# Attention and expert mixing on eight cores: how the first image's split queries and keys reach their rows

**Trace summary.** How to read it: one execution, slowest core, us unless ns; L and a number is a source line. 1 busy time by engine, 2 the same in 40 slices (tenths; PEclk the granted TensorE clock), 3 DMA queues, 4 the chain that set the end, 5 groups by cost and what they waited for, 6 DMA issues and landing times.

```text
span 277.5 us, 3766 instructions; the slowest of 8 cores (271.5 to 277.5 us)
## 1 busy us (share of the span) xinstructions
PE 256.9 (93%) x1308; PEld 92.8 (33%) x1308; DVE 194.9 (70%) x407; ACT 166.2 (60%) x330; POOL 57.2 (21%) x65
## 2 busy tenths in 40 slices
PE   5889719999999999999999999999999999999992
PEld 1237205423243232233232332322322422246451
DVE  5657505487978888887989898799988243627643
ACT  1188401276767778676677776677777776812430
POOL 9464007083291020040011004002000400000200
PEclk9795555699999999999999999999999999999798
DMA  5303574320046327010000001000000000000102
GB/s 149 59 0 79 146 189 102 97 74 2 1 130 176 123 57 191 17 41 1 2 0 3 5 7 35 2 0 1 4 5 18 24 2 0 0 2 0 57 0 66
DMA packets 8360, 12.95 MB, mean 47 GB/s; under 512 B 3480, under 2 KB 5400, under 8 KB 7904
## 3 DMA queue, kind: packets, MB, share of 16 engines
q1 hardware_dynamic: 8000, 12.54, 17.2%
q10 hardware_dynamic: 336, 0.11, 0.3%
HBM read 9.31 MB, written 3.19 MB: 45 GB/s over the span
## 4 chain that ended last, share of the span: by engine, by line
PE 82%; DMA 5%; DVE 4%; ACT 3%; SPq 2%; issue 1%; POOL 1%; DVEq 0%; ACTq 0%
PE ps L774 23%; PE ps L734 22%; PE ps L752 18%; PE ps L690 3%; PE ps L835 3%; DMA Qs<-q_scratch 2%; PE ps L609 2%; PE ps L597 2%; PE ps L656 2%; PE ps L667 1%; PE ps L623 1%; DMA k_scratch<-parts_all 1%; PE ps L557 1%; DVE same L1340 1%; PE ps L649 1%
## 5 line engine op out<-in xcount | busy, mean ns | idle before, releaser
L1276 DVE TENSOR_REDUCE hm<-ps 128x1 f32<-128x512 f32 x224 | 139.8, 683 | 36.5 <-PE ps L752 36.3
L1005 ACT ACTIVATE probs<-ps 128x512 f32<-128x512 f32 x256 | 132.7, 600 | 40.7 <-PE ps L734 40.6
L734 PE MATMUL ps<-Qs,Ks 111*128 111x512 bf16 x256 | 93.7, 381 | 1.0 <-ACT qkf L919 0.7
L752 PE MATMUL ps<-Ks,Qs 108*128 108x512 bf16 x224 | 86.2, 390 | 7.9 <-DMA Qs<-q_scratch 7.5
L774 PE MATMUL ps<-probs,V 128*32 128x512 f32 x512 | 68.2, 605 | 0.0
L734 PEld LDWEIGHTS ps<-Qs,Ks 111*128 111x128 bf16 x256 | 24.4, 98 | 67.7 <-ACT probs L1005 44.0
L1396 POOL TENSOR_TENSOR mparts<-mts,ones 16x128 bf16<-16x128 f32 x16 | 6.3, 392 | 147.3 <-ACT mts L926 146.7
L752 PEld LDWEIGHTS ps<-Ks,Qs 108*128 108x128 bf16 x224 | 22.3, 100 | 39.1 <-DVE hm L1276 15.0
L774 PEld LDWEIGHTS ps<-probs,V 128*32 128x32 f32 x512 | 10.1, 108 | 24.2 <-ACT probs L1005 22.7
L581 PE MATMUL ps<-Qs 12*128 12x512 f32 x32 | 14.0, 975 | 0.0
L1130 DVE CUSTOM_DVE_ANT_0 probs<-ps,probs 128x512 f32<-128x512 f32 x16 | 10.7, 691 | 4.6 <-PE ps L581 2.8
(11 more groups left out here) (125 smaller groups left out, 196.1 us busy)
## 6 DMA issues: line engine op xcount, KB each, us to landing
Ks<-k_scratch SPq DMA_DIRECT2D x12, 288.0 KB
Qs<-q_scratch SPq DMA_DIRECT2D x24, 144.0 KB
q_scratch<-parts_all SPq DMA_DIRECT2D x3, 288.0 KB, 3.0
X<-in_x SPq DMA_DIRECT2D x4, 192.0 KB, 4.6
den<-r_scratch SPq DMA_DIRECT2D x3, 256.0 KB
k_scratch<-parts_all SPq DMA_DIRECT2D x4, 144.0 KB
k_scratch<-parts_all SPq DMA_DIRECT2D x3, 192.0 KB, 2.8
out<-res SPq DMA_DIRECT2D x3, 192.0 KB, 2.1
```

Of the source, the lines that this page charges most:

```text
L734: mm = pe.matmul(ps[:, bank, n * queries:(n + 1) * queries], Ks[0:ROWS, b, g, j, kt * P:(kt + 1) * P], Qs[0:ROWS, b, half, g, j, tile * P: ...
L752: pe.matmul(ps[:, MXB + m % ROT, :], Qs[0:PAIRS, b, half, g, h, qt * P:(qt + 1) * P], Ks[0:PAIRS, b, g, h, kh * HALF:(kh + 1) * HALF], sta ...
L1005: nc.scalar.activation(probs[:, a % 2, j, :], ps[:, SCORE_BANKS[HG * a + j], :], ACT.Exp, scale=SCALE).then_inc(exp_done, 1)
L1276: nc.vector.tensor_reduce(hm[u % 2][:, h, qt, kh:kh + 1], ps[:, MXB + n % ROT, :], AX.X, ALU.max).then_inc(max_done, 1)
```

**Old kernel.**

| what | value |
|---|---|
| time, median of 3 runs | 279.06 us (278.37 to 303.09) |
| profiled execution, its own time | 279.32 us |
| its span, slowest core (all: 271.5 to 277.5) | 277.5 us |
| busy: PE / DVE / ACT / POOL | 256.9 / 194.9 / 166.2 / 57.2 us |
| chain that ended last | PE 82%, DMA 5%, DVE 4%, ACT 3%, SP's queue 2% |

**Reference program.**

```python
# x: 16 x 96 x 32 x 32 float32; 8 heads of 12 channels; 1024 positions an image
def attention(x, w_qkv, w_proj, b_proj):
    xt = x.reshape(b, c, n).transpose(0, 2, 1)
    qkv = einsum('bnc,oc->bno', xt, w_qkv).reshape(b, n, 3, 8, 12).transpose(2, 0, 3, 1, 4)
    q, k, v = qkv
    attn = softmax(einsum('bhnd,bhmd->bhnm', q, k) * 12 ** -0.5, -1)
    out = einsum('bhnm,bhmd->bhnd', attn, v).transpose(0, 2, 1, 3).reshape(b, n, c)
    return einsum('bnc,oc->bno', out, w_proj) + b_proj          # back to b, c, h, w

def mixture(x, gate_w, gate_b, w1, b1, w2, b2):                 # 4 experts of 96 hidden, top 2
    top_v, top_i = top_k(softmax(x_flat @ gate_w + gate_b, -1), 2)
    top_w = softmax(top_v, -1)                                  # per position
    present = (top_i[:, :, None] == arange(4)).any(0)           # over all positions of all images
    coef = einsum('ke,kbhw->ebhw', present, top_w.T.reshape(2, b, h, w))
    y = einsum('ebdhw,eod->ebohw', relu(einsum('bchw,edc->ebdhw', x, w1) + b1), w2) + b2
    return einsum('ebohw,ebhw->bohw', y, coef)

x = x + attention(group_norm(x, 32), ...)
x = x + mixture(group_norm(x, 32), ...)
```

**Change tried.** The parts of the first image go from `parts_all` straight into `Qs` and `Ks`, one transfer for each head (queries: each head and each of the three row blocks); the loads from DRAM stay for all the rest. The key rows of ones are written by three transfers in place of a GpSimd memset, and GpSimd clears `V` without waiting. Keys are cast, subtracted and split by halves of 512 columns. Pairs of matmuls on constants stand between the row-tiled matmuls. The projections of the second image's queries move from slots 8 to 10 to slots 13 and 15 (its keys' stay at 9 and 10), and the values' matmuls move by some slots. The second image's keys are split and stored ahead of its queries. The first maxima are placed from ScalarE's queue. `same` is made by ScalarE.

```diff
...
-SECOND = {UNIT: (0,), UNIT + 1: (1, 2), UNIT + 2: (3,)}
+SECOND_BANKS = (SC + 1, SC + 2)
+SECOND = {UNIT + 1: (0,), UNIT + 2: (1,)}
...
-        put(UNIT + i, "v", 0, i)
-        put(UNIT + 6 + 4 * i, "v", 1, i)
+        put(UNIT - 1 + i, "v", 0, i)
+        put(UNIT + 5 + 2 * i, "second", len(SECOND_BANKS) + i)
+        put(2 * UNIT + 4 + 3 * i, "v", 1, i)
...
-            def store_k_first(j):
-                sp.dma_start(k_dram[0, :, :, :, j * N:(j + 1) * N].rearrange("k g d n -> (g d) k n"),
-                             parts_all[VW * j:VW * j + UNITS * D, 1]).then_inc(k_out[0], 16)
-            def store_q_first(j):
-                sp.dma_start(q_dram[0, 0, :, :, :, j * HALF:(j + 1) * HALF].rearrange("k g d n -> (g d) k n"),
-                             parts_all[VW * j:VW * j + UNITS * D, 0, :, 0:HALF]).then_inc(q_out[0][0], 16)
+            def set_key_ones():
+                sp.wait_ge(warm_set, 2)
+                for r in range(PARTS):
+                    sp.dma_start(Ks[PAIRS + r:PAIRS + r + 1].rearrange("p b g h n -> p (b g h n)"),
+                                 warm[0:VW, P:P + HALF]).then_inc(key_ones, 16)
...
+            def load_k_first(g, k):
+                sp.wait_ge((k_hi, k_mid, k_parts)[k], HALVES)
+                for j in range(HG):
+                    r = VW * j + D * g
+                    sp.dma_start(Ks[k * PARTS * D:(k + 1) * PARTS * D, 0, g, j],
+                                 parts_all[r:r + D, 1, k].unsqueeze(1).broadcast_to([D, PARTS, N])).then_inc(k_in[0][g], 16)
+            def load_q_first(g):
+                sp.wait_ge(q_hi, 1)
+                sp.wait_ge(q_mid, 1)
+                sp.wait_ge(q_parts, 1)
+                for j in range(HG):
+                    r = VW * j + D * g
+                    for c in range(PARTS):
+                        sp.dma_start(Qs[c * PARTS * D:(c + 1) * PARTS * D, 0, 0, g, j],
+                                     parts_all[r:r + D, 0, :, 0:HALF]).then_inc(q_in[0][0][g], 16)
...
-                sp.wait_ge(k_hi, 1)
-                sp.wait_ge(k_mid, 1)
-                sp.wait_ge(k_parts, 1)
-                for j in range(HG):
-                    store_k_first(j)
-                sp.wait_ge(q_hi, 1)
-                sp.wait_ge(q_mid, 1)
-                sp.wait_ge(q_parts, 1)
-                for j in range(HG):
-                    store_q_first(j)
-                sp.wait_ge(key_ones, 1)
                 for g in (1, 0):
-                    for k in range(PARTS):
-                        load_k(0, g, k)
-                    load_q(0, 0, g)
+                    load_k_first(g, 0)
+                    load_k_first(g, 1)
+                    load_q_first(g)
+                    load_k_first(g, 2)
                 todo = {}
-                for m in range(len(MAXIMA)):
+                for m in range(1, len(MAXIMA)):
...
+                        pe.wait_ge(k0_ready, 1)
+                        pe.wait_ge(kd_ready, 1)
                         pe.wait_ge(q0_ready, 1)
-                        pe.wait_ge(kd_ready, 1)
                     if n == 1:
                         pe.wait_ge(k1_ready, 1)
-                    if n == 2:
-                        pe.wait_ge(k0_ready, 1)
                     if DIFFER_BANKS[n % RING] == MISC and n < RING:
                         pe.wait_ge(misc_out, number["mean", 1] + 1)
...
-                              k1[VW * j:VW * j + D, :], start=True, stop=True).then_inc(mx_ready, 1)
+                              k0[VW * j:VW * j + D, :], start=True, stop=True).then_inc(mx_ready, 1)
                 def project_later():
...
                     which, half = PIECES[i]
                     pe.wait_ge(xn_ready, 1)
-                    if SECOND_BANKS[i] == ACC:
-                        pe.wait_ge(max_done, SHARED)
-                    elif SECOND_BANKS[i] == LATER_BANK:
-                        pe.wait_ge(later_out, 1)
                     pe.matmul(ps[0:C, SECOND_BANKS[i], :], wqk_sb[:, which, :], xn[:, 1, half * HALF:(half + 1) * HALF],
                               start=True, stop=True).then_inc(second_mm, 1)
+                def second(i):
+                    which, half = PIECES[i]
+                    pe.wait_ge(xn_ready, 1)
+                    turn("second", i)
+                    pe.matmul(ps[0:C, MISC, :], wqk_sb[:, which, :], xn[:, 1, half * HALF:(half + 1) * HALF],
+                              start=True, stop=True).then_inc(misc_ready, 1)
                 def max_(m):
                     rows = HG * MAXIMA[m][2]
...
                 do_jobs(FIRST_MEANS)
                 keep_warm(8, MXB)
-                project_pad(0, 0, 0)
+                project_pad(1, 0, 0)
                 project_pad(1, 1, 1)
                 do_jobs(FIRST_MEANS + 2)
-                project_pad(1, 0, 2)
+                project_pad(0, 0, 2)
                 for n in range(SHARED + 2):
                     if n < SHARED:
                         difference(n)
                     if n >= 2:
                         score_half(n - 2)
+                    if n % WARM_PAIRS == 1 and RING <= n + 1 < SHARED:
+                        pe.wait_ge(raised_by, n + 1 - RING + 1)
+                        keep_warm(2, DIFFER_BANKS[(n + 1) % RING])
                 project_later()
                 pe.wait_ge(w_in, W_ALL)
+                do_jobs(UNIT - 1)
                 for slot in range(UNIT, SLOTS):
                     a = attended(slot)
                     if a == 0:
-                        pe.wait_ge(second_out, len(PIECES))
+                        pe.wait_ge(second_out, len(SECOND_BANKS))
+                        pe.wait_ge(later_out, 1)
+                        pe.wait_ge(key_ones, ONES_IN)
                     for j in range(HG):
...
-                act.wait_ge(pad_mm, 2)
+                act.wait_ge(pad_mm, 1)
+                nc.scalar.copy(k0, ps[:, PAD_BANKS[0], :]).then_inc(k0_ready, 1)
+                act.wait_ge(k0_ready, 1)
+                nc.scalar.copy(parts_all[:, 1, 0, 0:HALF], k0).then_inc(k_hi, 1)
+                act.wait_ge(kd_ready, 1)
                 nc.scalar.copy(k1, ps[:, PAD_BANKS[1], :]).then_inc(k1_ready, 1)
-                deviation(1)
-                act.wait_ge(kd_ready, 1)
-                nc.scalar.copy(k0, ps[:, PAD_BANKS[2], :]).then_inc(k0_ready, 1)
-                act.wait_ge(k0_ready, 1)
                 act.wait_ge(k1_ready, 1)
-                nc.scalar.copy(parts_all[:, 1, 0], k_first).then_inc(k_hi, 1)
+                nc.scalar.copy(parts_all[:, 1, 0, HALF:N], k1).then_inc(k_hi, 1)
+                act.wait_ge(q0_ready, 1)
+                nc.scalar.copy(parts_all[:, 0, 0, 0:HALF], q0).then_inc(q_hi, 1)
                 for n in range(SHARED):
                     raise_(n)
-                    if n == 0:
-                        act.wait_ge(q0_ready, 1)
-                        nc.scalar.copy(parts_all[:, 0, 0, 0:HALF], q0).then_inc(q_hi, 1)
-                    if n == 3:
-                        act.wait_ge(k_sub, 1)
-                        nc.scalar.copy(parts_all[:, 1, 1], k_rest).then_inc(k_mid, 1)
-                    if n == 5:
+                    if n in (0, 2):
+                        half = n // 2
+                        cols = slice(half * HALF, (half + 1) * HALF)
+                        act.wait_ge(k_sub, half + 1)
+                        nc.scalar.copy(parts_all[:, 1, 1, cols], k_rest[:, cols]).then_inc(k_mid, 1)
+                    if n == 1:
                         act.wait_ge(q_sub, 1)
                         nc.scalar.copy(parts_all[:, 0, 1, 0:HALF], q_rest).then_inc(q_mid, 1)
+                    if n == SHARED // 2:
+                        deviation(1)
                 act.wait_ge(later_mm, 1)
                 nc.scalar.copy(q_later, ps[0:C, LATER_BANK, :]).then_inc(later_out, 1)
-                act.wait_ge(gn_out, 2)
-                nc.scalar.activation(xn[:, 1, :], X[:, 1, :], ACT.Identity, bias=bi[:, 1:2],
-                                     scale=sc[:, 1:2]).then_inc(xn_ready, 1)
+                do_jobs(UNIT - 1)
...
+                    if slot == UNIT:
+                        act.wait_ge(gn_out, 2)
+                        nc.scalar.activation(xn[:, 1, :], X[:, 1, :], ACT.Identity, bias=bi[:, 1:2],
+                                             scale=sc[:, 1:2]).then_inc(xn_ready, 1)
+                    if slot == UNIT + 1:
+                        place_first_max()
                     for i in SECOND.get(slot, ()):
...
+            act.wait_ge(w_mean, 16)
+            nc.scalar.activation(same[:], gavg_sb[:], ACT.Copy, scale=float(GRP)).then_inc(same_set, 1)
...
-                dve.wait_ge(pad_mm, 1)
-                nc.vector.tensor_copy(q0, ps[:, PAD_BANKS[0], :]).then_inc(q0_ready, 1)
+                dve.wait_ge(pad_mm, 2)
+                dve.wait_ge(k0_ready, 1)
+                nc.vector.tensor_tensor(kd, ps[:, PAD_BANKS[1], :], k0, ALU.subtract).then_inc(kd_ready, 1)
                 do_jobs(FIRST_MEANS + 2)
```

(121 more changed lines are left out.)

**Outcome.** Change in run time: +3.0%.

| what | before | after |
|---|---|---|
| time, median | 279.68 us (4 runs) | 287.81 us (4 runs, 286.74 to 288.52) |
| ratio to before, 95% interval | | 1.0304 [1.0243, 1.0365] |
| profiled execution, its own time | 279.32 us | 287.53 us |
| its span, slowest core (all) | 277.5 us (271.5 to 277.5) | 285.8 us (280.8 to 285.8) |
| busy PE / DVE / ACT / POOL | 256.9 / 194.9 / 166.2 / 57.2 us | 268.0 / 192.6 / 166.8 / 50.6 us |

The kernel became 3.0% slower. One of the four runs before (303.09 us) and four of the five of the run without both the direct transfers and the constant matmuls were slow executions, over 1.5% above the fastest of their kernel, which the ratios leave out; the latter therefore has no ratio.

The account below looks back on a forecast made before the run. It took getting the first image's split parts into their rows as the bound. The loop would start at 47, 9.6 us earlier; moved projections give back 1.8, leaving 7.8 us: 271 us, range 264 to 280.

Parts of the forecast that it names:

- the price of an issue: Direct transfers of the first image's parts: estimated 0.55 us each to issue, so the 44 left from 20 end near 44.
- the prediction's own sum: First group's rows: 44 issues left from 20 us at 0.55 each end near 44, and the rows land near 47.
- sentence on the slower outcome: Before and into the loop: issues at 0.75 us, first group lands near 54, half clock, 283 us; chance of slower 0.08.
- A second term: Second group's landing, near 33, to the loop: 11 us without two projections and one batch, so a start near 44.
- The head: Start of the kernel: without the key-ones memset that holds GpSimd for 6.92 us, about 1.6 us sooner.
- The last part: First image's split key parts: with halved casts, the last ready near 20 us, where it was 23.24.
- moved projections: Alternating loop: two projections moved into it, 0.9 us each at full clock, give back 1.8 us.

**Why the prediction was wrong.**

It forecast 271 us and an interval of 264 to 280; the kernel took 287.81, ratio 1.0304 [1.0243, 1.0365].

**The main cause.** SyncE had 48 direct transfers to issue in place of 8 stores and 12 loads, at 0.82 us each: 39 us of one queue. It was done at 55.5 us, the first group's rows were there at 58.4, and the loop that alternates scores and probabilities, whose start sets the rest, began 2.5 us later than before instead of earlier. Shown three ways: with the stores and loads through DRAM put back and everything else of the change kept, the ratio to before is 1.0019 [0.9992, 1.0045]; with half of the direct transfers issued by GpSimd instead, 0.999 [0.9946, 1.0033]; with the constant matmuls taken out and the transfers kept, still 1.0308 [1.023, 1.0387].

**The step that failed** is the price of an issue. The prediction took 0.55 us, between a load's 0.75 and a store's 0.34, though the new transfers have the form of the loads: 36 rows written in SBUF from 12 rows of 3 parts or copies. They cost 0.77 each with 0.05 between, a little above the load. The trace of before already had the better estimate: loads of 288 KB and of 144 KB took the same 0.75 to issue, which spoke against a lower price for smaller pieces. At 0.82 the prediction's own sum, 44 issues from 20 us on and 3 us to land, gives 59 us for the first group's rows, near the 58.4 measured. Its sentence on the slower outcome (0.75 an issue, clock at half into the loop, 283) had the right mechanism and was given 8%; there the sum gives 56 us for the rows and not the 54 it names, and the 283 is not worked out.

**A second term was too small.** The prediction let the search for the maxima of the second unit begin when its rows land, near 33 us, and end 11 us later, so that the loop could start near 44 but for the first group's rows. With the stores and loads through DRAM put back, no transfer held the search, and it began only at 39.2 us (core 0): the row-tiled matmuls before it ran until 35.6, and a projection and a batch of values stood between. It took 12 us, near the 11 expected. So at 0.55 us an issue the loop would, by an estimate from that run, have waited for the search, until about 51 us, and not have started at 47; and with the issuing shared between two queues the time is that of the kernel before, not 271.

**One queue or several.** The Trainium skill, on its page "DMA: Bandwidth & Descriptors", section "Issuing engines are not separate DMA queues", says that starting DMAs from several engines saves only the issuing sequencer's time, usually small relative to the DMA itself. For a single transfer that is so here too, 0.82 us to issue against 3.6 us for the last landing. But in this kernel only the last landing is on the path, while the issues stand on it one behind the other from 18.5 to 54.7 us, so that the time saved on the sequencer decided.

**What held.** The head became shorter, by 1.7 us on the slowest cores where 1.6 was expected: the first normalisation started at 8.69 us and not 10.38. The small `same` operation had taken 3.72 us on VectorE beside a GpSimd memset and ended just after it; on ScalarE it took 0.28. (The Trainium skill, page "SBUF — State Buffer", section "Who interferes with whom", says that GpSimd and a VectorE operation such as `tensor_scalar` in its two-port mode hold a port pair for a whole instruction, and the later one blocks. The trace of before fits that: the operation ended at 7.73 us, the memset at 7.66. But the operation changed engine and form and the memset went, so no run separates these.) The last part was ready at 19.9 us, near the 20 expected.

**What was missed beside it.** The twelve constant matmuls, in pairs between the row-tiled ones, run on the full array; in the trace the row-tiled matmuls before a pair end as it begins, and the next begin as it ends. At half clock a pair cost about 1 us: the row-tiled stretch took 21.5 us with them and 15.4 without, all else of the change kept. They did not keep the clock up: it was at half from 16 to 18 us on, where it had been from 18 to 20 before. In this kernel that is hidden, since TensorE waited for the rows anyway (7.8 us with them; 9.8 and 4.3 on another core without). With the DRAM path back the traces put it at about 2.5 us of the loop's start (51.15 against 48.7).

**The clock.** The loop started at half clock on all eight cores and got the full one 3 to 6 us later; in the kernel before every core began it at full clock. On five cores the full clock had come back at 48 to 50 us, while TensorE worked on the search, and fell to half again in the 7 to 9 us in which it then stood idle; on the other three, the slowest among them, it was at half from 18 us on. With the moved projections that makes first to last score 187.8 us where it was 184.5. The moved projections alone are worth 1.9 of it (186.4 on cores at full clock with the DRAM path put back), close to the 1.8 expected.

**Why the loss did not turn into a gain with the issue out of the way.** With the DRAM path put back the loop starts 4.9 us earlier than before. 1.9 go to the moved projections. On six of the eight cores in the profiled execution the rest arrives (spans of 271.4 to 273.0 us; before, the median core had 275.1). The other two begin the earlier loop at half clock and end at 275.5 and 276.2, and the slowest core is the metric. Before, the loop began later, when the clock was back on every core.

**Open.** From the last score to the end the median core takes 2.0 us more than before, nearly all of it behind the issue of the last store: 5.7 us against 3.7. Without the constant matmuls it is there as well (5.5); with the DRAM path put back, or the issuing shared with GpSimd, it is not (3.6 and 3.7). No run isolates what it is. The slowest core is a case of its own: there the granted clock was at half once more from 273 to 279 us, and the last twelve matmuls took 4.8 us where core 0, at full clock, took 2.7.

**What to carry to other kernels.**

Before splitting a transfer into pieces, price the issue on the queue that will start them, from a row with the same kind of access pattern: number of pieces times that price, then one landing. When it exceeds the round trip that is saved, share the pieces between queues or keep the detour. Then ask what else holds the stage that waits for them: here TensorE itself was busy with the search until about 51 us. And when the metric is the slowest of several cores, a start brought forward is worth only what the core whose clock comes back last can use.

**What the runs showed of the hardware.**

- Issuing one transfer into SBUF on SyncE's queue took mostly 0.7 to 0.8 us, for 4 KB (maxima), 36, 72, 144 and 288 KB alike, and 0.34 to 0.43 for most weights and the quickest stores. What decides between the two prices no run isolates.
- GpSimd issued the same transfers faster than SyncE, 0.57 against 0.82 us each, by the traces' spans.
- Pairs of full-array matmuls among row-tiled ones did not hold TensorE's clock at full (0.50 from 20 to 60 us on the slowest core), and cost about 6 us of its time.
